# Block transposition on VectorE with small DMAs, in place of TensorE transpositions, in a filtered graph layer

### What does this kernel compute?

```python
sim = jnp.tanh(adj * adj)
filt = sim * (adj > 0)
vals, idx = jax.lax.top_k(filt, 350)            # per row
keep = jnp.arange(350)[None, :] < jnp.sum(filt != 0, axis=1)[:, None]
new_adj = jnp.zeros_like(filt).at[rows, idx].set(jnp.where(keep, vals, 0.0))
h2 = jnp.tanh(x @ W_proj + b_proj)
feat = jax.nn.relu(new_adj @ (h2 @ W_gcn) + b_gcn)
out = layernorm(x + feat)                       # over the 128 columns, eps 1e-5
```

### What does the change do?

For the first 14 of the 16 groups PE's four transpositions are left out. DVE transposes `feat` in 32x32 blocks into SBUF (`turn_blocks`, at chunk 5 of the next group), and SP issues 16 DMAs of 32 partitions x 512 bytes, SBUF to SBUF, which bring the blocks to their partitions. `finish` moves from chunk 6 to chunk 7, waits for these DMAs, and adds from SBUF, with reordered views, instead of from PSUM. The last two groups keep `turn_back`. The two new buffers share memory with `junk`, which ACT writes in the last group alone (beside PE's warm-up); ACT waits for the 14th `finish` before that.

```diff
-    RELU_AT, TURN_AT, FINISH_AT = CHUNKS // 4 + 1, CHUNKS // 2, 3 * CHUNKS // 4
+    RELU_AT, TURN_AT, BLOCKS_AT, FINISH_AT = CHUNKS // 4 + 1, CHUNKS // 2, CHUNKS // 2 + 1, CHUNKS - 1
...
-        junk = sb("junk", [D, 2, STRIPS // TILES, QUARTER], BF16)
+        junk_sb = sb("junk", [D, STRIPS // TILES * QUARTER])
+        junk = junk_sb[:, :].bitcast(BF16).rearrange("p (t i n) -> p t i n", t=2, n=QUARTER)
...
+        turned_sb, back_sb = junk_sb[:, 0:GROUP], junk_sb[:, GROUP:2 * GROUP]
+        BY_BLOCKS = GROUPS - 2
...
+                if g < BY_BLOCKS:
+                    sp.wait_ge(feat_turned, g + 2)
+                    for a in range(4):
+                        for q in range(4):
+                            sp.dma_start(back_sb[32 * a:32 * a + 32, D * q:D * q + D],
+                                         turned_sb[32 * q:32 * q + 32, D * a:D * a + D]).then_inc(back_moved, 16)
...
-                V.tensor_tensor(y_sb[:, :], acc[:, g % 2, :], x_sb[:, :], ALU.add).then_inc(y_ready, 1)
+                if g < BY_BLOCKS:
+                    dve.wait_ge(back_moved, 256 * (g + 1))
+                    by_rows = [rows.rearrange(order, q=4, r=32) for rows, order in
+                               ((y_sb[:, :], "p (t q r) -> p t q r"), (back_sb, "p (q t r) -> p t q r"),
+                                (x_sb[:, :], "p (t q r) -> p t q r"))]
+                    V.tensor_tensor(by_rows[0], by_rows[1], by_rows[2], ALU.add).then_inc(y_ready, 1)
+                else:
+                    V.tensor_tensor(y_sb[:, :], acc[:, g % 2, :], x_sb[:, :], ALU.add).then_inc(y_ready, 1)
...
+            def turn_blocks(g):
+
+                dve.wait_ge(feat_ready, g + 1)
+                if g >= 1:
+                    dve.wait_ge(back_moved, 256 * g)
+                V.transpose(turned_sb.rearrange("p (a t r) -> p t a r", a=4, r=32),
+                            feat[:, :].rearrange("p (t a r) -> p t a r", a=4, r=32)).then_inc(feat_turned, 1)
...
+                    if c == BLOCKS_AT and 1 <= g <= BY_BLOCKS:
+                        turn_blocks(g - 1)
                     turn(k - 1)
...
+                if c == 0:
+                    act.wait_ge(y_ready, BY_BLOCKS + 2)
...
-                if c == TURN_AT and g >= 1:
+                if c == TURN_AT and g > BY_BLOCKS:
                     turn_back(g - 1)
```

More of the change, by code:

```diff
@@ L135, in build @@
         feat_turned = sem("feat_turned")
+        back_moved = sem("back_moved")
         y_ready = sem("y_ready")
```

### Where does the old version spend its time?

One profiled execution on the slowest core, in us unless ns is written; L12 is line 12 of the kernel. 1 busy time (PEld: TensorE's weight loads), 2 busy tenths in 40 slices (PEclk: granted clock), 3 DMA queues, 4 the chain that ended last, 5 costly groups with the idle time before them and its releaser, 6 DMA issues.

```text
span 1021.1 us, 9126 instructions
## 1 busy us (share of the span) xinstructions
PE 1001.5 (98%) x3311; PEld 441.4 (43%) x3311; DVE 931.0 (91%) x459; ACT 926.1 (91%) x481; POOL 807.4 (79%) x1075
## 2 busy tenths in 40 slices
PE   9999999999999999999999999999999999999995
PEld 6543444444444444444444444444444444444442
DVE  0899999999999989899998999999899999989992
ACT  6799989989898998989899898999989899899993
POOL 6497989888997988798797888888789788878301
PEclk9999999999999999999999999999999999999998
DMA  9988988989898988989888897988889798888501
GB/s 316 348 288 289 319 298 283 306 271 318 264 311 290 296 290 279 311 260 309 291 280 280 289 320 243 312 294 279 282 284 316 248 314 294 280 293 293 199 1 32
DMA packets 167711, 282.57 MB, mean 277 GB/s; under 512 B 83056, under 2 KB 100080, under 8 KB 167664
## 3 DMA queue, kind: packets, MB, share of 16 engines
q0 software_dynamic: 147456, 269.03, 78.8%
q1 hardware_dynamic: 19632, 12.73, 4.1%
q10 hardware_dynamic: 576, 0.20, 0.1%
HBM read 277.17 MB, written 4.19 MB: 276 GB/s over the span
## 4 chain that ended last, share of the span: by engine, by line
PE 85%; DVE 7%; issue 3%; DMA 2%; ACT 2%; POOL 1%; SPq 0%; POOLq 0%
PE acc L560 78%; PE work L545 6%; DVE a_tiles L330 3%; DVE t_tiles L339 3%; DMA a_tiles<-in_adj 1%; ACT t_tiles L421 1%; POOL a_tiles L654 1%; PE acc L568 1%; DMA g_sb<-in_x 1%; DVE a_tiles L332 0%; ACT a_tiles L399 0%; DVE stats L309 0%; DVE y_sb L304 0%; SPq L258 0%; DVE o_sb L373 0%
## 5 line engine op out<-in xcount | busy, mean ns | idle before, releaser
L560 PE MATMUL acc<-t_tiles,g_sb 128*128 128x512 f32 x2048 | 896.2, 595 | 5.2 <-ACT t_tiles L421 5.1
L654 POOL DMA_DIRECT2D a_tiles<-in_adj x1024 | 748.4, 739 | 154.3 <-PE work L545 88.6
L560 PEld LDWEIGHTS acc<-t_tiles,g_sb 128*128 128x128 f32 x2048 | 383.7, 190 | 493.3 <-issue 483.1
L339 DVE STREAM_TRANSPOSE t_tiles<-a_tiles 128x4096 f32<-128x4096 f32 x128 | 568.1, 4439 | 30.0 <-ACT a_tiles L399 28.9
L421 ACT ACTIVATE t_tiles<-t_tiles 128x4096 f32<-128x4096 f32 x128 | 461.8, 3608 | 61.6 <-DVE t_tiles L339 61.0
L399 ACT ACTIVATE a_tiles<-a_tiles 128x4096 f32<-128x4096 f32 x104 | 375.1, 3606 | 0.0
L332 DVE TENSOR_SCALAR a_tiles<-a_tiles 128x4096 f32<-128x4096 f32 x104 | 234.6, 2256 | 0.0
L330 DVE SCALAR_TENSOR_TENSOR a_tiles<-a_tiles 128x4096 f32<-128x4096 f32 x24 | 105.2, 4385 | 28.3 <-DMA a_tiles<-in_adj 28.3
L545 PE MATMUL work<-a_tiles,fold_bf 128*32 128x512 bf16 x960 | 65.4, 390 | 1.3 <-issue 1.3
L632 POOL TENSOR_TENSOR o_sb<-y_sb,mean 128x512 f32<-128x512 f32 x15 | 27.1, 1804 | 39.1 <-DVE var_eps L324 38.8
L545 PEld LDWEIGHTS work<-a_tiles,fold_bf 128*32 128x32 bf16 x960 | 19.8, 94 | 53.0 <-issue 37.8
(11 more groups left out here) (51 smaller groups left out, 122.6 us busy)
## 6 DMA issues: line engine op xcount, KB each, us to landing
a_tiles<-in_adj POOLq DMA_DIRECT2D x1024, 256.0 KB, 4.8
x_sb<-in_x SPq DMA_DIRECT2D x16, 256.0 KB, 2.9
out_dram<-o_sb SPq DMA_DIRECT2D x16, 256.0 KB, 3.3
g_sb<-in_x SPq DMA_DIRECT2D x3, 1024.0 KB, 10.3
g_sb<-in_x SPq DMA_DIRECT2D x4, 256.0 KB, 4.1
eye_sb<-in_eye ACTq DMA_DIRECT2D x1, 64.0 KB, 3.4
wp_sb<-in_L_gnn_W_proj ACTq DMA_DIRECT2D x1, 64.0 KB, 3.7
wg_sb<-in_L_gnn_W_gcn ACTq DMA_DIRECT2D x1, 64.0 KB, 5.9
```

The source lines that it names most:

```text
L339: V.transpose(t_tiles[:, k % T_RING, :].rearrange("p (b i r) -> p i b r", i=STRIPS, r=32), a_chunk(k).rearrange("p i (b r) -> p i b r", r= ...
L560: ins = T.matmul(acc[:, g % 2, :], g_sb[:, c, b, :], t_tiles[:, k % T_RING, b * GROUP:(b + 1) * GROUP], start=(c == 0 and b == 0), stop=(c ...
L654: pool.dma_start(a_tiles[32 * q + j:32 * q + 32:4, n % A_RING, :, :], strips[j::4, :, at:at + RUN]).then_inc(a_loaded[n % A_RING], 16)
```

### What were the times without the change?

| | |
|---|---|
| median of 3 runs (range) | 1023.24 us (1022.82 to 1024.23) |
| the profiled execution's own time | 1022.84 us |
| its span | 1021.1 us |
| PE / DVE / ACT / POOL busy | 98% / 91% / 91% / 79% of the span |
| mean TensorE clock granted | 0.997 of full speed |
| chain that ended last, by engine | PE 85%, DVE 7%, issue 3%, DMA 2%, ACT 2%, POOL 1% |
| DMA | 282.57 MB, mean 277 GB/s |

### What did the forecast say?

PE was taken to bound the kernel, with the added work beside it: 1023.24 - 6.2 us of transpositions = 1017.0 us; given as 1017.2 us, range 1014.5 to 1023.5, faster 0.75, same 0.12, slower 0.13.

### What happened to the run time?

The edit hardly moved the run time (+0.41%).

| | before | after |
|---|---|---|
| median of 6 runs each (range) | 1023.99 us (1022.82 to 1025.45) | 1028.46 us (1027.87 to 1028.64) |
| ratio after / before, 95% interval | | 1.0041 (1.0031 to 1.0052) |
| the profiled execution's own time, its span | 1022.84, 1021.1 us | 1028.55, 1026.8 us |
| PE / DVE / ACT / POOL busy | 1001.5 / 931.0 / 926.1 / 807.4 us | 998.7 / 940.0 / 925.3 / 836.6 us |
| mean TensorE clock granted | 0.997 | 0.995 |

The change makes the kernel 4.5 us slower. PE does have less to do (998.7 us busy against 1001.5), and still the end comes later. The page of the kernel after shows where the chain that ended last runs now, and the groups and DMA issues that answer to the earlier trace rows; in a group's row the columns are line, engine, operation, output and input, count, then busy us, mean ns of one, and the idle time before them.

The account below looks back on a forecast made before the run.

Parts of the forecast that it names:

- What PE was worth: PE's stream: leaving the transpositions out of 14 groups, 0.44 us each, shortens it by 6.2 us.
- That leaves DVE just inside PE's shorter period.: DVE per group: its waits, together about 2.8 us, leave room for the added turn within PE's shortened period.
- The block turn: DVE, one added 128x512 transposition per group: an eighth of the large turn's 4.44 us, 0.55 us.
- part of it falls into that wait: DVE's added 0.55 us turn stands just before a turn that waits for ACT, so that wait partly absorbs it.
- The small DMAs: SP's sixteen issues per group: some three times the 2.9 us of a load of x, with about 15 us available.
- still inside: The 16 transfers land within the two chunks, about 15 us, between the block transposition on DVE and the finish.
- The strongest counter-case: DVE and ACT, not PE, set the pace: about 0.8 us a group over 14 groups, 1028 us; slower given 0.13.
- a slower addition: In the finish on DVE: strided addition from SBUF costs more than from PSUM; part of about 0.8 us a group.

### Why was the prediction wrong?

The forecast was 1017.2 us, 1014.5 to 1023.5, by taking 14 x 0.44 = 6.2 us of transpositions out of PE's stream; measured were 1028.46 us, 4.5 us more than the 1023.99 before.

**What PE was worth: right in kind.** PE's period did fall from 60.24 to 59.80 us per group, and a kernel that leaves out the 16 small DMAs (so the blocks are not brought to their partitions) and keeps the finish at chunk 6 took 1015.78 us against 1023.95. With nothing else in the way, the forecast's gain is there, and 2 us more: in that kernel DVE enters the last group 67 products ahead of PE, in the kernel before 61, and six products take PE about 2.8 us (an estimate from 14.95 us for 32).

**The step that failed: "That leaves DVE just inside PE's shorter period."** It was read from an average: DVE waited 2.8 us per group, 2.0 for ACT's squares and 0.8 for the transpositions, and all of it was taken as room. But a wait for ACT is no room when ACT in turn waits for DVE: the two form a loop with a period of its own. That period stood in the trace: from one group's first chunk on DVE to the next it took 59.08 us in the second to the fifth group, where PE did not yet hold DVE back. So the room under PE's 59.80 was 0.72 us, and not the 2.8 less the 0.44 by which PE's period shrinks.

**What filled it: the finish's new place, which the prediction gave no price at all.** Moving the finish from chunk 6 to chunk 7 in the kernel before, and nothing else, took 1028.40 us, the same as the whole change (1028.46), and 60.18 us per group. This is the main cause. The loop can be followed in the timelines of the two engines. Kernel before, DVE (the bracket is the idle time before an instruction and what ended it):

```profile
189.77 4.45 DVE L339 STREAM_TRANSPOSE t_tiles<-a_tiles 128x4096 f32<-128x4096 f32 x1 [0.39 <-ACT a_tiles L399]
194.13 0.65 DVE L304 TENSOR_TENSOR y_sb<-acc,x_sb 128x512 f32<-128x512 f32 x1
...
196.51 2.29 DVE L332 TENSOR_SCALAR a_tiles<-a_tiles 128x4096 f32<-128x4096 f32 x1
198.71 4.44 DVE L339 STREAM_TRANSPOSE t_tiles<-a_tiles 128x4096 f32<-128x4096 f32 x1
203.07 4.38 DVE L330 SCALAR_TENSOR_TENSOR a_tiles<-a_tiles 128x4096 f32<-128x4096 f32 x1
207.37 4.43 DVE L339 STREAM_TRANSPOSE t_tiles<-a_tiles 128x4096 f32<-128x4096 f32 x1
```

and ACT:

```profile
152.76 3.62 ACT L421 ACTIVATE t_tiles<-t_tiles 128x4096 f32<-128x4096 f32 x1 [3.35 <-DVE t_tiles L339]
...
186.13 3.60 ACT L399 ACTIVATE a_tiles<-a_tiles 128x4096 f32<-128x4096 f32 x1
...
193.76 3.60 ACT L399 ACTIVATE a_tiles<-a_tiles 128x4096 f32<-128x4096 f32 x1
...
211.84 3.62 ACT L421 ACTIVATE t_tiles<-t_tiles 128x4096 f32<-128x4096 f32 x1 [3.35 <-DVE t_tiles L339]
```

From 152.76 us ACT works without a pause to the square of chunk 5; DVE's turn of that chunk waits for it and starts at 189.77, 37.01 us later. From there DVE works without a pause through the finish, the cut of chunk 7, the turn of chunk 6, the square of the next group's first chunk and the turn of chunk 7, and ACT waits for this last one until 211.84, 22.07 us. Together 59.08 us. Kernel after, DVE:

```profile
544.99 0.70 DVE L335 STREAM_TRANSPOSE junk<-feat 128x512 f32<-128x512 f32 x1
546.64 4.45 DVE L365 STREAM_TRANSPOSE t_tiles<-a_tiles 128x4096 f32<-128x4096 f32 x1 [0.95 <-ACT a_tiles L427]
...
553.66 4.45 DVE L365 STREAM_TRANSPOSE t_tiles<-a_tiles 128x4096 f32<-128x4096 f32 x1 [0.40 <-ACT a_tiles L427]
...
561.28 4.45 DVE L365 STREAM_TRANSPOSE t_tiles<-a_tiles 128x4096 f32<-128x4096 f32 x1 [1.00 <-ACT a_tiles L427]
565.65 0.65 DVE L320 TENSOR_TENSOR y_sb<-junk,x_sb 128x512 f32<-128x512 f32 x1
...
568.02 4.42 DVE L356 SCALAR_TENSOR_TENSOR a_tiles<-a_tiles 128x4096 f32<-128x4096 f32 x1
572.36 4.44 DVE L365 STREAM_TRANSPOSE t_tiles<-a_tiles 128x4096 f32<-128x4096 f32 x1
```

and ACT:

```profile
516.66 3.62 ACT L451 ACTIVATE t_tiles<-t_tiles 128x4096 f32<-128x4096 f32 x1 [4.46 <-DVE t_tiles L365]
...
557.65 3.60 ACT L427 ACTIVATE a_tiles<-a_tiles 128x4096 f32<-128x4096 f32 x1
...
576.83 3.62 ACT L451 ACTIVATE t_tiles<-t_tiles 128x4096 f32<-128x4096 f32 x1 [4.45 <-DVE t_tiles L365]
```

Now DVE meets the turn of chunk 6 early and waits 1.00 us there for ACT; the finish comes behind that turn, when ACT has nothing left but to wait 4.45 us. ACT's part of the loop is 561.28 - 516.66 = 44.62 us, DVE's 576.83 - 561.28 = 15.55 us, together 60.17. Against before, ACT's part grew by 7.61 us (a tanh, a count and a square that used to run beside the finish) and DVE's fell by 6.52. The finish, 2.4 us on DVE, lies on the loop in both kernels, but at chunk 6 part of it cost nothing: ACT's square of chunk 6 ended at 197.36 us and DVE's turn of that chunk began at 198.71, so without those 2.4 us before it DVE would have waited there for ACT for about 1 us (an estimate). At chunk 7 the whole finish stands between that square and ACT's next tanh, and the loop is 60.17 - 59.08 = 1.09 us longer.

**The sum.** From the second to the last group the loop costs 14 x 60.17 = 842.4 us. Before it was 838.5 us: four groups at 59.08, one at 60.03, nine at about 60.24. So the loss lies in the early groups: the later ones were no faster before than after. In the early ones DVE had gained a lead over PE, 61 products when it entered the last group against 49 after the change (51 with the finish moved alone, where PE still ran without a gap), and in the last group DVE, at 8.66 us a chunk, is slower than PE, at 14.95 / 2 = 7.48, and lives on that lead. Difference 3.9 us; the profiled executions differ by another 1.7 us at the start, which no experiment explains, and the medians by 4.5 us.

**The block turn** was put at 0.55 us and took 0.70; "part of it falls into that wait" was right, and in fact all of it: the wait for ACT behind it went from 1.57 to 0.95 us, and without the small DMAs and with the finish at chunk 6 the groups took 59.09 us with the turn, against 59.08 without it.

**The small DMAs** were put at some three times 2.9 us and took about 16.6 us, from the first issue at 305.03 to the last landing at 321.58; "still inside" held only because the finish had been moved. With the finish at chunk 6 and the DMAs kept, the kernel took 1064.71 us.

**The strongest counter-case** named the right limiter, DVE and ACT setting the pace. That its time of 1028 us was the measured one is luck: it came from the block turn, a slower addition (0.65 us measured, no slower than the 0.69 from PSUM) or late DMAs, and none of these was the cause.

The Trainium skill, "Perfetto Trace Analysis", section "Identifying the Most-Contended Engine", advises to optimize the engine of the highest occupancy first, and to judge TensorE's headroom by its FLOP rate and its weight loads' busy share instead. By occupancy that is PE here, at 98% (its weight loads 43%), and the 1015.78 us show that the time is there; but the next limit, 59.08 us of a loop in which DVE and ACT were 91% busy each, lay only 2% below it, and no occupancy shows its length.

### What carries over to other kernels?

Room is what an engine waits for the bottleneck, not all that it waits: when two engines wait for each other, follow their loop once around and compare its period with the bottleneck's, best in a stretch where the bottleneck does not yet hold them back. An operation that fills one engine's wait for another is worth its place; price a move in the order of instructions like any added work. A lead that an engine gains over the bottleneck early on is worth time where that engine is the slower one at the end. A chain of waits that passes through a transfer convicts it only if nothing lies between its landing and the instruction that waited for it.

### What did the runs show of the hardware?

POOL's subtraction in the normalisation (128x512, two inputs) took a median 1.74 us before and 4.08 us after, and 4.09 us where the finish alone was moved; without the small DMAs it was 1.05 us with the finish at chunk 6 and 4.05 us at chunk 7. Where it is long it begins beside DVE's square of a whole chunk (L356 from 507.85 to 512.27 us, the subtraction from 509.08 to 513.17 us) and ends 0.9 us behind it; in the kernel before, one that began 0.8 us before that square's end also ended 0.9 us behind it (506.12, 507.03). So POOL appears to stand until DVE's instruction is over. The Trainium skill, "SBUF — State Buffer", section "SBUF: two separate sides", states that a DVE operation with two SBUF inputs and a GpSimd operation that reads SBUF exclude each other for the whole instruction; the trace agrees, with the numbers above. Every kernel with the finish at chunk 7 has the long subtraction, so no run here separates the two; but from 190 to 914 us DVE waited for POOL nowhere, and for a load of adj once, 0.3 us, after the change and not at all with the finish moved alone. So it does not show on the path.

The 16 DMAs of 16 KB came off SP's queue one in about 0.6 us (median 591 ns, the longest 1490 ns) and landed 5.4 us after issue, while one load of x of sixteen times the size took 2.9 us in the kernel before. With the finish at chunk 7 that load itself took 8.7 us, and 8.2 us with the finish moved alone, where there are no small DMAs; it then starts in another stretch of the loads of adj. What delays it there stays open.
